# A selective-scan and expert block on eight cores: the first group of B by masks, the next three by DMA

### Which function is being tuned?

```python
xn = _rmsnorm(x, norm_w)                       # x is already a layernorm of the input
proj = einsum('bld,pd->blp', xn, x_proj_w)     # 8 + 64 (B) + 64 (C) rows
delta = softplus(einsum('blr,dr->bld', delta_lo, dt_proj_w) + dt_proj_b)
A = -exp(A_log)
def step(h, inp):                              # chunks of 64 tokens, state of 64 per channel
    dt, bt, ct, xt = inp
    h = exp(dt[..., None] * A) * h + dt[..., None] * bt[:, None, :] * xt[..., None]
    return h, einsum('mdn,mn->md', h, ct)
attn = einsum('bld,od->blo', y + x * D, out_proj_w)
x = x + layernorm(attn)
# then 8 experts, top 2 of a softmax gate, hidden 512, gelu; x = x + layernorm(experts)
```

### Which lines change?

Only the first group of B (8 states) is masked, eight parts on VectorE and eight on GpSimd. The other three groups of the first span go by 16 DMAs into parts of the tile that GpSimd zeroes first; these DMAs are issued ahead of those of the second span. The layouts of `b_rep` and `b_spread` change so that a group is contiguous. `u_slots` is written in two pieces of 128 tokens, the first ahead of the masks and the second behind them. The products of the second half's projection move behind the first drives, with four fewer of the TensorE products that only keep it busy. One decay is made earlier on ScalarE, and `u_rows` copies stand elsewhere among the decays.

```diff
-WARM = (5, 5, 5, 8, 4)
-DVE_MASKS = 13
+WARM = (5, 5, 5, 8)
+DVE_MASKS = 8
-        b_rep = sb("b_rep", [P, HALVES, SPANS, HBLOCKS, SPAN], BF16)
-        b_spread = [sb(f"b_spread{i}", [P, BLOCK, HBLOCKS, SPAN], BF16) for i in range(SPANS)]
+        b_rep = sb("b_rep", [P, HALVES, GROUPS, HBLOCKS, GROUP], BF16)
+        b_spread = [sb(f"b_spread{i}", [P, BLOCK, SPAN // GROUP, HBLOCKS, GROUP], BF16) for i in range(SPANS)]
...
-            def spread(h, k):
-
+            def spread(h, k, first=0):
+
+                groups = slice(k * SPAN // GROUP + first, (k + 1) * SPAN // GROUP)
                 for t in range(BLOCK):
-                    sp.dma_start(b_spread[k][t:P:BLOCK, t, :, :].rearrange("s q n -> s (q n)"),
-                                 b_rep[t:P:BLOCK, h, k, :, :].rearrange("s q n -> s (q n)")
+                    sp.dma_start(b_spread[k][t:P:BLOCK, t, first:, :, :].rearrange("s g q n -> s (g q n)"),
+                                 b_rep[t:P:BLOCK, h, groups, :, :].rearrange("s g q n -> s (g q n)")
                                  ).then_inc(spread_loaded[h * SPANS + k], 16)
             c_rows_of(0)
+            sp.wait_ge(first_span_zeroed, 1)
+            sp.wait_ge(b_rep_ready, 2)
+            spread(0, 0, 1)
             sp.wait_ge(spread_zeroed, 1)
             sp.wait_ge(spread_zeroed_dve, 1)
-            sp.wait_ge(b_rep_ready, 2)
             spread(0, 1)
...
             power_in(0)
             power_in(1)
+            nc.gpsimd.memset(b_spread[0][:, :, 1:, :, :].rearrange("p t g q n -> p t (g q n)"), 0.0).then_inc(first_span_zeroed, 1)
             pool.wait_ge(b_rep_ready, 2)
             pool.wait_ge(late_loaded, 16)
             for t in range(DVE_MASKS, BLOCK):
...
-                                                 const["spread_mask"][:, t:t + 1].to_broadcast([P, HBLOCKS * SPAN]), ALU.mult)
+                                                 const["spread_mask"][:, t:t + 1].to_broadcast([P, HBLOCKS * GROUP]), ALU.mult)
...
+            act.wait_ge(a_ready, 1)
+            act.wait_ge(delta_ready, 1)
+            decays(0, 0, 0, 1)
             u_hi(0)
             b_rows(0, 0)
             u_mid(0)
             b_rows(0, 1)
-            act.wait_ge(a_ready, 1)
-            act.wait_ge(delta_ready, 1)
-            for d in range((GROUPS + TWICE) * GROUP + 1):
+            for d in range(1, (GROUPS + TWICE) * GROUP + 1):
...
-                pe.wait_ge(u_slots_ready, h + 1)
+                pe.wait_ge(u_slots_ready, h * HTILES + w // TCHUNKS + 1)
...
             turn_u(0, 0)
             turn_u(0, 1)
-            project(1)
-            project_dt(1)
-            keep_warm(WARM[4])
             show_drive(0)
-            turn_u(0, 2)
             show_drive(1)
             show_c(0)
-            turn_u(0, 3)
+            turn_u(0, 2)
             for i in range(1, LAST):
                 if i + 1 < STEPS:
                     show_drive(i + 1)
                 if i < STEPS:
                     show_c(i)
+                if i == 1:
+                    turn_u(0, 3)
+                    project(1)
+                if i == 2:
+                    project_dt(1)
...
-            u_slots_of(0)
-            mask_first_span()
+            u_slots_of(0, 0)
+            mask_first_group()
+            u_slots_of(0, 1)
             scan(0)
...
                 if i == U_SLOTS_AT:
-                    u_slots_of(1)
+                    u_slots_of(1, 0)
+                if i == U_SLOTS_AT + 1:
+                    u_slots_of(1, 1)
...
-U_ROWS_AFTER = ((7, 9, 11, 13), (53, 53, 61, 64))
+U_ROWS_AFTER = ((5, 8, 10, 12), (53, 53, 61, 64))
```

More of the change, by code:

```diff
@@ L282, in sandwich_kernel @@
         spread_zeroed = sem("spread_zeroed")
+        first_span_zeroed = sem("first_span_zeroed")
         spread_zeroed_dve = sem("spread_zeroed_dve")
@@ L455, in _ @@
             pool.wait_ge(constants_set, 1)
-            zeros = b_spread[1][:, :, :, :].rearrange("p t q n -> p (t q n)").bitcast(F32)
+            zeros = b_spread[1][:, :, :, :, :].rearrange("p t g q n -> p (t g q n)").bitcast(F32)
             nc.gpsimd.memset(zeros[:, DVE_ZEROS:], 0.0).then_inc(spread_zeroed, 1)
@@ L476, in _ @@
             for t in range(DVE_MASKS, BLOCK):
-                masked = nc.gpsimd.tensor_tensor(b_spread[0][:, t, :, :].rearrange("p q n -> p (q n)"),
+                masked = nc.gpsimd.tensor_tensor(b_spread[0][:, t, 0, :, :].rearrange("p q n -> p (q n)"),
                                                  b_rep[:, 0, 0, :, :].rearrange("p q n -> p (q n)"),
-                                                 const["spread_mask"][:, t:t + 1].to_broadcast([P, HBLOCKS * SPAN]), ALU.mult)
+                                                 const["spread_mask"][:, t:t + 1].to_broadcast([P, HBLOCKS * GROUP]), ALU.mult)
             masked.then_inc(spread_masked_pool, 1)
@@ L591, in b_rows @@
                 blocks = slice(k * HBLOCKS // 2, (k + 1) * HBLOCKS // 2)
-                nc.scalar.copy(b_rep[:, h, :, blocks, :].rearrange("p k q n -> p q k n"),
-                               (y_bank, misc)[k][:, :].rearrange("p (q k n) -> p q k n", k=SPANS, n=SPAN)).then_inc(b_rep_ready, 1)
+                nc.scalar.copy(b_rep[:, h, :, blocks, :].rearrange("p g q n -> p q g n"),
+                               (y_bank, misc)[k][:, :].rearrange("p (q g n) -> p q g n", g=GROUPS, n=GROUP)).then_inc(b_rep_ready, 1)
             def u_rows_of(h, w):
@@ L762, in show_drive @@
                 h, g, w = ORDER[i]
[L763 to L770, removed]
+                k, part = divmod(g, SPAN // GROUP)
+                if w == 0 and h == 0 and g == 0:
+                    pe.wait_ge(spread_masked, 1)
+                    pe.wait_ge(spread_masked_pool, 1)
+                elif w == 0 and (part == 0 or h == 0 and g == 1):
+                    pe.wait_ge(spread_loaded[h * SPANS + k], 16 * BLOCK)
                 if g == 0:
@@ L778, in show_drive @@
                     last = nc.tensor.matmul(to[:, n, :, :], u_rows[:, h * HBLOCKS + q, :],
-                                            b_spread[k][:, :, q, first:first + GROUP],
+                                            b_spread[k][:, :, part, q, :],
                                             start=True, stop=True)
@@ L1023, in b_slots_of, with u_slots_of, mask_first_group @@
                 last.then_inc(b_slots_ready, 1)
-            def u_slots_of(h):
+            def u_slots_of(h, n):
                 dve.wait_ge(u_lo_ready, h + 1)
                 wait_for(dve, u_turned, HCHUNKS * h)
+                tile = h * HTILES + n
+                blocks = slice(n * SLOTS, (n + 1) * SLOTS)
                 for s in range(PARTS):
                     many = min(PARTS, SLOTS - s * PARTS)
-                    last = nc.vector.tensor_copy(u_slots[:, :, s * PARTS:s * PARTS + many, :],
-                                                 u_part[:, s, toks(h)].rearrange("p (q a t) -> p q a t", a=1, t=BLOCK)
-                                                 .to_broadcast([P, HBLOCKS, many, BLOCK]))
+                    last = nc.vector.tensor_copy(u_slots[:, blocks, s * PARTS:s * PARTS + many, :],
+                                                 u_part[:, s, tile * P:(tile + 1) * P].rearrange("p (q a t) -> p q a t", a=1, t=BLOCK)
+                                                 .to_broadcast([P, SLOTS, many, BLOCK]))
                 last.then_inc(u_slots_ready, 1)
-            def mask_first_span():
+            def mask_first_group():
                 dve.wait_ge(b_rep_ready, 2)
@@ L1040, in mask_first_span @@
                 for t in range(DVE_MASKS):
-                    last = nc.vector.tensor_scalar(b_spread[0][:, t, :, :].rearrange("p q n -> p (q n)"),
+                    last = nc.vector.tensor_scalar(b_spread[0][:, t, 0, :, :].rearrange("p q n -> p (q n)"),
                                                    b_rep[:, 0, 0, :, :].rearrange("p q n -> p (q n)"),
```

### What does the profiler show before the change?

One profiled execution on the slowest core, in us unless ns is written; L12 is line 12 of the kernel. 1 busy time (PEld: TensorE's weight loads), 2 busy tenths in 40 slices (PEclk: granted clock), 3 DMA queues, 4 the chain that ended last, 5 costly groups with the idle time before them and its releaser, 6 DMA issues.

```text
span 207.7 us, 3238 instructions; the slowest of 8 cores (203.9 to 207.7 us)
## 1 busy us (share of the span) xinstructions
PE 179.6 (86%) x1023; PEld 123.7 (60%) x1023; DVE 167.2 (80%) x321; ACT 102.2 (49%) x263; POOL 100.1 (48%) x94
## 2 busy tenths in 40 slices
PE   4895598858979999966989989996999699999990
PEld 1453343313354543643658867775887599999990
DVE  5469899999999899669799999999979965352323
ACT  2179596699429975404222233332213256666660
POOL 7308405867747577431545746792554563031001
PEclk9999955555555555585599999999599879999998
DMA  5002039120000068000000000000000000000000
GB/s 85 24 19 27 14 55 319 54 24 0 0 0 11 17 168 231 21 12 0 3 0 0 0 0 3 2 2 3 13 2 0 3 0 0 17 2 0 16 0 13
DMA packets 9465, 6.02 MB, mean 29 GB/s; under 512 B 2264, under 2 KB 8424, under 8 KB 9448
## 3 DMA queue, kind: packets, MB, share of 16 engines
q1 hardware_dynamic: 9448, 5.82, 11.4%
HBM read 4.96 MB, written 0.46 MB: 26 GB/s over the span
## 4 chain that ended last, share of the span: by engine, by line
PE 34%; DVE 21%; issue 12%; ACT 4%; DVEq 0%; POOLq 0%; POOL 0%; ACTq 0%
DVE state L1056 9%; PE h_bank L858 7%; PE drive L778 6%; PE y_bank L871 6%; DVE term L1072 5%; PE misc L820 5%; PE c_rows L797 3%; ACT decay L615 3%; PE drive L871 2%; PE drive L858 1%; DVE attn_shift L1094 1%; PE c_rows L858 1%; DVE ffn_acc L1143 1%; DVE gate_p L1116 1%; PE misc L838 1%
## 5 line engine op out<-in xcount | busy, mean ns | idle before, releaser
L528 POOL TENSOR_TENSOR y_acc<-y_acc,term 128x512 f32<-128x512 f32 x56 | 71.1, 1272 | 37.8 <-DVE term L1072 37.4
L1056 DVE TENSOR_TENSOR_SCAN state<-decay,drive 128x512 f32<-128x512 f32 x64 | 77.6, 1213 | 4.2 <-PE drive L778 3.4
L778 PE MATMUL drive<-b_spread,u_rows 128*128 128x128 bf16 x256 | 55.1, 406 | 9.6 <-DVE state L1056 5.9
L649 ACT ACTIVATE hidden<-h_bank,late 128x128 f32<-128x128 f32 x96 | 30.7, 364 | 50.4 <-PE h_bank L858 50.1
L615 ACT ACTIVATE decay<-delta,a_neg 128x252 f32<-128x252 f32 (+1 forms) x88 | 45.4, 591 | 9.1 <-DVE state L1056 7.4
L778 PEld LDWEIGHTS drive<-b_spread,u_rows 128*128 128x128 bf16 x256 | 33.8, 154 | 23.6 <-DVE state L1056 15.2
L1072 DVE TENSOR_TENSOR term<-state,c_rows 128x512 f32<-128x512 f32 x56 | 37.2, 664 | 0.0
L858 PE MATMUL h_bank<-z2T,w_up 128*128 128x128 f32 x192 | 34.8, 308 | 0.0
L797 PE MATMUL c_rows<-c_sb,chunk_rows 12*128 12x512 bf16 (+1 forms) x64 | 32.5, 507 | 1.2 <-DVE term L1072 1.2
L858 PEld LDWEIGHTS h_bank<-z2T,w_up 128*128 128x128 f32 x192 | 27.8, 208 | 5.5 <-issue 3.1
L871 PE MATMUL y_bank<-w_down,hidden 128*128 128x128 f32 x192 | 27.1, 287 | 1.2 <-DVE ffn_acc L1143 0.8
(11 more groups left out here) (153 smaller groups left out, 173.3 us busy)
## 6 DMA issues: line engine op xcount, KB each, us to landing
w_up<-in_W SPq DMA_DIRECT2D x1, 2048.0 KB
w_down<-in_W SPq DMA_DIRECT2D x8, 256.0 KB
b_spread<-b_rep SPq DMA_DIRECT2D x48, 8.0 KB
x_in<-in_x SPq DMA_DIRECT2D x2, 128.0 KB, 3.2
out<-z_tok SPq DMA_DIRECT2D x4, 64.0 KB, 1.6
c_parts_dram<-cb_part SPq DMA_DIRECT2D x2, 96.0 KB, 2.4
c_sb<-c_parts_dram SPq DMA_DIRECT2D x6, 32.0 KB
late<-in_late SPq DMA_DIRECT2D x1, 160.5 KB, 3.7
```

Of the source, the lines that this page charges most:

```text
L528: nc.gpsimd.tensor_tensor(sums, sums, term[:, a % TERM_RING, :, :], ALU.add).then_inc(term_added, 1)
L649: nc.scalar.activation(hidden[:, unit % HIDDEN_RING, :], up_bank(unit)[:, 0:P], ACT.Gelu, bias=b_up[:, e, k:k + 1]).then_inc(hidden_ready, 1)
L778: last = nc.tensor.matmul(to[:, n, :, :], u_rows[:, h * HBLOCKS + q, :], b_spread[k][:, :, q, first:first + GROUP], start=True, stop=True)
L1056: nc.vector.tensor_tensor_scan(state[:, i % STATE_RING, :], decay[:, decay_slot(h, g), w, :, :].rearrange("p n t -> p (n t)"), drive[i % 2 ...
```

### How fast was the old version?

| what | value |
|---|---|
| time of the profiled execution | 209.48 us |
| its span on the slowest core | 207.7 us (all cores: 203.9 to 207.7) |
| PE / DVE / ACT / POOL busy | 86% / 80% / 49% / 48% of the span |
| scans on DVE (L1056) | 64, mean 1213 ns |
| products by C (L1072, to `term`) | 56, mean 664 ns |
| storing `c_parts_dram`, issue to landing | 2.4 us |
| storing `out`, issue to landing | 1.6 us |

### Did it help?

New time over old: 1.015, so slower.

The changed kernel takes 212.81 us (median of 4 runs, 212.21 to 213.56); the kernel before took 209.51 beside it (4 runs). The ratio is 1.015, with a 95% interval of 1.0095 to 1.0205: slower, where a small gain was forecast, and outside the forecast range. In some executions the cores of one die run at a lower granted clock and take some per cent longer; every ratio leaves these out, so it differs a little from the quotient of the medians given beside it.

A forecast was written before the change was run, and what follows sets the result against it. VectorE's order was taken to bound the kernel: a first scan 3.8 us earlier, mostly lost to DMAs at the second group, leaving 1.2 us, less some 0.1 for splitting. It predicted 208.3 us, 205.8 to 210.5.

The forecast's parts named there:

- the forecast range: Kernel time: 208.3 us predicted, 205.8 to 210.5, with chance 0.87 for within 2% and 0.04 for slower by over 2%.
- VectorE's order sets the first scan: VectorE copies u's slots until 18.7 us and masks until 23.5; only then can it scan, at 24.26.
- an earlier start reaches the end: From the first scan to slice 16 VectorE is nearly full, so an earlier start should reach the end.
- The first scan: Start of VectorE's scans: at about 20.5 us, 3.8 us earlier.
- the two pieces of the copy of u: About half of the 2.52 us copy leaves the first turns' way; the other half, 1.3 us, fills VectorE until about 20.
- The step that failed: GpSimd's zeroing of 6,144 elements: 5.3 us, after 8.5 us in an idle stretch, ending before B is ready at 16.2.
- Eight masks of 128 columns on VectorE: Before the first scan: 0.13 to 0.2 us each, 1.0 to 1.6 in all, against 4.78.
- The DMAs of the next three groups: At the second group, 16 DMAs land at about 28.3 us; the fifth scan starts at 29.3, losing most of the gain.
- The forecast for that case: Without the DMA wait at the second group, the fifth scan would start near 27.2 us.
- Splitting the second half's copies of u: Splitting the second half's slots on VectorE costs some 0.1 us.
- The lasting gain: What remains after the DMA wait at the second group: 1.2 us, fifth scan at 29.3 where it stood at 30.51.
- The strongest way to the other side: Late w_up traffic holds back C's rows, or a TensorE pause puts more work at the lower clock: 211 us.

### Why was the prediction wrong?

The main cause of the loss is the zeroing that the change gives to GpSimd at 8.5 us. While it writes SBUF, for 5.22 us, VectorE's normalisation of the second half stands still and takes 5.27 us in place of 0.60. VectorE works in order, and B, u and the first scan are behind it, so all of them come 2.9 us late. Added alone to the kernel before, the zeroing costs the whole loss (ratio 1.0191, interval 1.012 to 1.0262; the change itself 1.015, interval 1.0095 to 1.0205). Done by ScalarE at 2 us instead, it leaves the change faster than the kernel before (0.9926, interval 0.9887 to 0.9964).

The Trainium skill has this in "SBUF — State Buffer", section "Who interferes with whom": VectorE in a two-port mode, which copies and scalar operations from SBUF to SBUF can enter, and GpSimd share a pair of ports, and whoever issues first holds it for the whole instruction. The traces agree: held were the normalisation (5.27 us) and, with the zeroing held back until 8.78 us, the copies of B's slots (2.01 us for 0.84). Not held were an operation that reads PSUM (0.48 us) and a subtraction with both inputs in SBUF (0.42 us), and the section gives the latter a conflict only with GpSimd instructions that read SBUF.

Point by point:

- That VectorE's order sets the first scan, and that an earlier start reaches the end, was right. With the zeroing moved, the median fifth scan stood 2.0 us earlier and the median span 1.9 us shorter; with the zeroing added to the old kernel, 2.8 later and 2.8 longer. What was won by the fifth scan did not all reach the end in each kernel, though: with the second half's projection also put back ahead of the first drives, 2.7 us at the fifth scan left 1.7 at the end.
- The first scan was forecast at about 20.5 us, 3.8 us earlier. In the changed kernel it came at 23.4 on the median core, and at 20.3 with the zeroing out of the way. That this second figure agrees so well is partly luck: VectorE's eight masks took 2.64 us where 1.0 to 1.6 were forecast, and the two pieces of the copy of u took 0.97 and 0.63 where each was put at some 1.3.
- **The step that failed** was: "GpSimd's new zeroing ... starts after 8.5 us in an idle stretch and ends before B is ready at 16.2." Start, length (5.3 us forecast, 5.22 measured) and end were right. The stretch was idle on GpSimd, but what VectorE did in it was never looked at, and the zeroing was priced at nothing; alone it delays the median fifth scan by 2.8 us and lengthens the median span by as much. The kernel before has VectorE's normalisation in that stretch, at 8.49 us, a scalar operation from SBUF to SBUF. It shows the hold itself, too. VectorE's three copies of u at 16.25 us stand beside GpSimd's masks of 1.1 us each and take 2.52 us in all. The last of them took 1.13 us; the same copy in the second half, with GpSimd idle, took 0.28:

```profile
17.64 1.13 DVE L1031 COPY w_down<-u_part 128x512 bf16<-128x512 bf16 x1
```

```profile
57.59 0.28 DVE L1031 COPY w_down<-u_part 128x512 bf16<-128x512 bf16 x1
```

- Eight masks of 128 columns on VectorE were to take 1.0 to 1.6 us and took 2.64, while GpSimd made its own eight beside them. The median was 436 ns for 128 columns, where the kernel before had 373 for 512. On the slowest core the seventh mask, begun at 22.08 us as GpSimd's last one was ending (22.11), took 250 ns. So the two engines held each other up here, too, though it was not tried alone. By the same section of the Trainium skill, both kinds of mask can ask for the shared ports.
- The DMAs of the next three groups were to take back most of the earlier start. In the changed kernel they did make the fifth drive wait, 0.9 to 3.7 us. But it was not the only limit. With the zeroing moved, no core waits for them, and when the drives need no DMA there, no gain shows (0.9955 against 0.9926). The forecast for that case was a fifth scan near 27.2 us, and it came at 28.8. The second half's projection, put between the first drives at the lower clock (1.17 and 1.22 us for its products, 0.65 and 0.59 before), takes as long. With the projection put back ahead of the drives the DMA wait is there, at 1.4 to 2.4 us, and it ends 1.7 to 1.8 us after the last of the 16 issues began, at 26.1 to 27.5 us, where the landing was forecast at 28.3. Only without either, the projection between the drives and the DMA wait, did the time from the first to the fifth scan come back to 6.25 us, with a ratio of 0.983 (two runs). The prediction priced one and left the projection out of its sum.
- Splitting the second half's copies of u was to cost some 0.1 us. Before, the three copies took 1.89 us in all; after, each of the two sets takes 1.62, as each meets one of GpSimd's sums (1.38 us, from 58.62 and 61.87 us), and one copy of each set took 1.28 us where the others took 0.25. In every kernel with the split the median scan falls back by 1.3 us against the kernel before from the 17th scan to the 19th. All but 0.3 of it is made up by the 25th, so this term is small but three times its forecast.
- The lasting gain was forecast as 1.1 to 1.2 us; without the zeroing on GpSimd it measured a ratio of 0.9926, some 1.5 us. That is near, but for another reason than the forecast's: what held the fifth scan (28.5 us, 29.3 forecast) was the projection and not the DMAs. The term missing from the sum is the zeroing, 3 us at the first scan (23.4 against 20.3). A further 1.3 us between the first and the fifth scan (9.7 against 8.4) also goes with it.
- The strongest way to the other side was given as late traffic or a pause on TensorE, with 211 us. The loss is there without either, in the kernel before with the zeroing alone added. TensorE's clock adds to it on the slowest core: it was granted 0.50 from 100 to 110 us (0.82 on the slowest core before), and the stretch from the 33rd scan to the 46th took 38.1 us there and 34.1 to 34.8 on the other seven. That goes with this core's loss of 4.0 us, where the median core lost 2.8. With the zeroing alone added, the two slowest cores show the same 0.50 and 38.1 us. Why the clock came back later on them was not tried.

### What carries over to other kernels?

An engine's idle stretch is free only if what it is given there takes nothing that a busy engine needs: before work is put on GpSimd, read VectorE's rows in the same stretch, and look for copies and scalar operations from SBUF to SBUF. A zeroing depends on nothing, so it can go early to ScalarE, as here, or to a stretch in which VectorE waits. And where two waits end within a microsecond of each other, taking one away shows nothing of its price: take both away once, then put back each.

### What did the runs show of the hardware?

- The hold lasted to the end of GpSimd's instruction: one instruction of 5.22 us made a pair of 0.6 us wait 4.7 us. A mask of 1.1 us did it to a copy of 0.28, and a sum of 1.38 us to a copy of 0.25. In the same traces VectorE's zeroing of 1,280 elements ran beside GpSimd's 2,816 without any hold: it took 1.12 us, and GpSimd's 2.44, that is 0.87 ns for an element on both.
- GpSimd's zeroing costs nearly the same for an element of two bytes as for one of four: 6,144 bf16 in 5.22 us, 2,816 f32 in 2.44. ScalarE wrote the same bytes as 3,072 f32 in 2.75 us.
- In the changed kernel the fifth drive, which waits for 16 DMAs, started 2.8 to 3.9 us after the 16th issue began (28.28 to 31.85 us on the slowest core). With the projection put first and the zeroing on ScalarE it started 1.7 to 1.8 us after it. From the first issue this is 12.2 to 13.1 us against 10.8 to 11.2. A packet of the instruction queue, 16 KB, ran in that stretch (29.31 to 30.63 us on the slowest core). But one ran beside the last DMA of the quicker kernel, too (from 26.11 us on core 0, with its 16th issue at 25.06 and the drive at 26.74). What held the DMAs up was not tried, so the 1.3 us lost between the first and the fifth scan beside the 3 us stays open in its mechanism.
